# An adaLN block (linear attention and FP4 feed-forward): projection banks, the state product, the start in halves and the order at the seam

**Profile.** The page is one execution under the profiler, slowest core; times in us unless marked ns, Lnnn a source line. Parts: engine busy times, 40 slices in busy tenths (PEclk is TensorE's granted clock), DMA queues, the critical chain, the costliest instruction groups (busy, mean ns, idle before and its releaser), DMA issues.

```text
span 193.1 us, 3469 instructions; the slowest of 8 cores (188.1 to 193.1 us)
## 1 busy us (share of the span) xinstructions
PE 172.0 (89%) x1197; PEld 130.8 (68%) x1197; DVE 140.1 (73%) x349; ACT 101.3 (52%) x205; POOL 113.3 (59%) x160
## 2 busy tenths in 40 slices
PE   2989889999969998999989989698599999999784
PEld 2973555644757854578868868565488887888663
DVE  0479898873778672475877887797598899867871
ACT  2226979789868674362756365415134534333420
POOL 5397462698277846032474897568586876443540
PEclk9999999999996999999999999969969999999999
DMA  5999950000000000000000000000000000000010
GB/s 104 249 301 305 329 194 8 0 0 2 0 0 3 0 3 0 0 3 2 0 5 0 3 0 3 0 0 0 0 2 31 2 27 27 3 27 27 0 54 31
DMA packets 6677, 8.43 MB, mean 44 GB/s; under 512 B 514, under 2 KB 5506, under 8 KB 6660
## 3 DMA queue, kind: packets, MB, share of 16 engines
q1 hardware_dynamic: 6512, 8.19, 14.2%
q10 hardware_dynamic: 148, 0.01, 0.1%
HBM read 7.16 MB, written 1.05 MB: 42 GB/s over the span
## 4 chain that ended last, share of the span: by engine, by line
PE 48%; DVE 22%; ACT 10%; issue 9%; POOL 6%; DMA 3%; ACTq 0%; POOLq 0%; DVEq 0%
PE banks L985 14%; PE banks L1008 7%; PE banks L844 4%; PE banks L871 4%; PE banks L958 3%; DMA brow<-kv_bias 3%; PE banks L896 3%; PE banks L887 2%; ACT ex L617 2%; PE banks L919 2%; ACT ex L622 2%; DVE f_h L1295 2%; DVE f_hmax L1302 2%; POOL rstd L371 2%; ACT f_h L704 2%
## 5 line engine op out<-in xcount | busy, mean ns | idle before, releaser
L985 PE MATMUL banks<-guH,f_xqTH 128*128 128x512 f32 (+1 forms) x48 | 19.4, 404 | 3.2 <-DVE hqTL L1254 2.2
L427 POOL TENSOR_SCALAR_AFFINE_SELECT sT<-sT 128x1024 f32<-128x1024 f32 x8 | 8.8, 1095 | 18.1 <-ACT sT L657 18.0
L985 PE MATMUL banks<-guH,f_xqTL 128*128 128x512 f32 (+1 forms) x48 | 18.9, 393 | 0.0
L985 PE MATMUL banks<-guL,f_xqTH 128*128 128x512 f32 (+1 forms) x48 | 18.8, 391 | 0.0
L1008 PE MATMUL banks<-wdH,hqTH 128*128 128x256 f32 (+1 forms) x48 | 15.6, 324 | 1.8 <-DVE hqTL L1251 1.8
L813 PE MATMUL banks<-wqkv,hT 128*128 128x512 f32 x32 | 15.6, 609 | 1.2 <-ACT banks L599 0.9
L844 PE MATMUL banks<-hT,wqkv 128*128 128x512 f32 x32 | 15.1, 605 | 1.0 <-DVE phiT L1161 0.9
L460 POOL TENSOR_TENSOR f_ha<-f_ha,f_hnsc 128x704 f32<-128x704 f32 (+2 forms) x10 | 11.4, 1149 | 7.3 <-DVE f_ha L1288 7.0
L473 POOL TENSOR_TENSOR f_hv<-f_h,f_hr 128x704 f32<-128x704 f32 (+2 forms) x10 | 11.5, 1149 | 7.2 <-DVE f_hr L1308 7.2
L704 ACT ACTIVATE f_h<-banks 128x704 f32<-128x704 f32 x8 | 6.1, 758 | 17.3 <-PE banks L985 17.3
L1161 DVE SCALAR_TENSOR_TENSOR phiT<-banks,bqk,ex 128x512 f32<-128x512 f32 x8 | 6.0, 751 | 11.6 <-ACT ex L622 11.6
(11 more groups left out here) (172 smaller groups left out, 508.5 us busy)
## 6 DMA issues: line engine op xcount, KB each, us to landing
phiT<-x_first SPq DMA_DIRECT2D x2, 512.0 KB, 8.1
X<-x_own SPq DMA_DIRECT2D x2, 512.0 KB, 11.9
wmod_sb<-wmod SPq DMA_DIRECT2D x1, 1024.0 KB, 13.0
out<-X SPq DMA_DIRECT2D x8, 128.0 KB, 1.7
raw_d<-w_down SPq DMA_DIRECT2D x1, 704.0 KB, 11.4
raw_gu<-w_gate SPq DMA_DIRECT2D x1, 640.0 KB, 10.6
raw_gu<-w_up SPq DMA_DIRECT2D x1, 640.0 KB, 10.9
wmod_sb<-wmod SPq DMA_DIRECT2D x1, 512.0 KB, 7.8
```

The lines of the kernel that those rows point to most:

```text
L427: nc.gpsimd.affine_select(out=b, in_=b, compare_op=ALU.is_ge, fill=0.0, base=0, pattern=[[0, HPC], [1, P]], channel_multiplier=-1).then_in ...
L985: last = nc.tensor.matmul(banks[:, 3 * p + piece, 0:w], x[:, p, kc, :], g[:, kc, lo:lo + w], start=(n == 0), stop=(n == len(products) - 1))
```

**Starting point.**

| what | value |
|---|---|
| device time, median of 3 | 195.04 us (193.57 to 196.3) |
| the profiled execution: its time, span of its slowest core | 194.89 us, 193.1 us |
| spans of the 8 cores | 188.1 to 193.1 us, granted clock 0.999 to 0.973 |
| busy PE, DVE, POOL, ACT | 172.0, 140.1, 113.3, 101.3 us |
| first past projection starts | 14.50 us |
| gate/up product of tile 0: start, length | 119.22 us, 3.86 us |
| gate/up product of tile 1: start, length | 126.61 us, 5.62 us |

**Reference program.**

```python
mod = (silu(c) @ wmod).reshape(4, 6, 1, 256)           # sa, ca, ga, sb, cb, gb
h = layernorm(x) * (1 + ca) + sa                       # x: 4 x 2048 x 256
q, k = (elu(heads(h @ W.T + b)) + 1 for W, b in ((Wq, bq), (Wk, bk)))   # 16 heads of 16
v = heads(h @ Wv.T + bv)
kv, ks = cumsum(k (x) v, axis=token), cumsum(k, axis=token)
x = x + ga * (merge(q @ kv / (q . ks + 1e-6)) @ Wo.T + bo)
h = layernorm(x) * (1 + cb) + sb
# fp4(): blocks of 16 scaled by max|.|/6 and rounded to the E2M1 grid, then scaled back
g, u = fp4(h) @ fp4(w_gate).T, fp4(h) @ fp4(w_up).T    # 256 -> 704
x = x + gb * (fp4(silu(g) * u) @ fp4(w_down).T)        # 704 -> 256
```

**Change tried.**

- The eight numerator products of the running state (weights: a padded state of 128 columns per set of four heads, four products) become two products per tile, with the queries as weights and the state of 8 heads x 17 columns as moving data; they are added to the transposed numerators at the end of the slot, so the wait for the state moves there too.
- The own projections q1, k0, v1 and kt0 go to banks 0 and 2, the score banks that are free at that time; the past projections rotate over three banks, and the bias is put in two tiles ahead.
- The first four tiles of x are loaded, normalised, transposed and modulated in two halves. Small bias operations go from GpSimd to VectorE and from VectorE to ScalarE.
- At the seam the transpose of tile 1 for the gate/up product, with its split, stands ahead of tile 0's product; the last output product stands behind tile 1's, in bank 7; VectorE does slot 17's attention part behind its feed-forward part, and the second norm's shift is computed on GpSimd, which VectorE no longer waits for.
- Copies of whole gate/up weights get a buffer for each half of the contraction; the gain columns are computed three slots later.

```diff
-BIAS_FROM = 2
-WARM_UP, KEEP_WARM = 16, {"mod": 2, "xT1": 3}
+BIAS_FROM, KV_BANKS = 2, 3
+WARM_UP, KEEP_WARM = 20, {"mod": 2, "xT": 3}
...
-    start = [("mod",), ("front", 0, "xT0"), ("front", 0, "xT1"), ("bias",)]
-    late = {3: [("gain",)], 4: [("rows", 0)], 5: [("rows", 1)]}
+    start = [("mod",), ("front", 0, "xT0", 0), ("front", 0, "xT1", 0), ("bias",), ("front", 0, "xT0", 1), ("front", 0, "xT1", 1)]
+    late = {4: [("rows", 0)], 5: [("rows", 1)], 6: [("gain",)]}
...
-        common = (2, 3, 6, 7) if s < PAST - 1 else (6, 7)
+        common = (3, 6, 7) if s < PAST - 1 else (6, 7)
         if s == PAST - 1:
             common, turn = (2, 3, 0, 6, 7), 0
+        scored = {"q1": 2, "k0": 0, "v1": 2, "kt0": 0} if s > PAST else {}
         for job in order[s]:
-            if job[0] == "kv":
-                bank[job] = job[1] % 2
+            if job[0] == "front" and job[2] in scored:
+                bank[job] = scored[job[2]]
+                continue
+            if job in (("mT", TILES - 1), ("y", TILES - 1)):
+                bank[job] = {"mT": 6, "y": 7}[job[0]]
+                continue
+            if job[0] in ("kv", "bias"):
+                bank[job] = job[1] % KV_BANKS if job[0] == "kv" else BIAS_FROM
                continue
...
-        state = sb("state", [P, 2, SETS, RG, RW])
+        state = sb("state", [P, 2, DC, HPC, VE])
...
-        gu_whole = sb("gu_whole", [P, FF], stack=prep)
+        gu_whole = sb("gu_whole", [P, DC, FF], stack=prep)
...
-            load_x(0)
+            for half in range(2):
+                two = slice(2 * half, 2 * half + 2)
+                sp.dma_start(x_past[:, two, :], x_tiles[0][:, two, :]).then_inc((in_first, in_x[0])[half], 16)
...
+            def first_rstd(half):
+                two = slice(2 * half, 2 * half + 2)
+                pool.wait_ge(of_half("ve_ready", half), 1)
+                nc.gpsimd.tensor_tensor(rstd[:, 0, two], var_eps[:, 0, two], mhalf[:, 0:2], ALU.pow).then_inc(of_half("rstd_ready", half), 1)
...
+                if is_own(s - 3) and (s - 3) % 2:
+                    n = (s - 3 - PAST) // 2
+                    two = slice(2 * n, 2 * n + 2)
+                    pool.wait_ge(S["var1_ready"], n + 1)
+                    nc.gpsimd.tensor_tensor(rstd1[:, two], var_eps1[:], mhalf[:, 0:2], ALU.pow).then_inc(S["rstd1_ready"], 1)
+                    pool.wait_ge(S["rstd1_ready"], n + 1)
+                    nc.gpsimd.tensor_tensor(nmr1[:, two], nmean1[:], rstd1[:, two], ALU.mult).then_inc(S["nmr1_ready"], 1)
...
+            def biases():
+                nc.scalar.activation(bqk1[:], bqk, ACT.Copy, bias=1.0)
+                nc.scalar.activation(bqkn[:], bqk, ACT.Copy, scale=-1.0).then_inc(W["bqk_ready"], 1)
+                nc.scalar.activation(vext[:, :, :, :, DH:VE].rearrange("p a t h e -> p (a t) (h e)"),
+                                     flag.unsqueeze(1).broadcast_to([P, 2 * GT, HEADS]), ACT.Copy).then_inc(W["onecol_ready"], 1)
...
-                if BIAS_FROM <= s + 1 < PAST:
-                    if s + 1 == BIAS_FROM:
-                        bias_rows()
-                    bias_in(s + 1)
                 if s < PAST:
                     past_values(s)
+                if s == 0:
+                    bias_rows()
+                if BIAS_FROM < s + 2 < PAST:
+                    bias_in(s + 2)
+                if s == 0:
+                    first_modulate(1)
...
+                if T == 0:
+                    x_high(1)
...
-                if there(1):
-                    act.wait_ge(F["xT"], T + 2)
-                    after(act, F["gu"], T)
-                    nc.scalar.activation(xqTH[:, (T + 1) % 2], xT_ps[(T + 1) % 2], ACT.Copy).then_inc(F["xTH"], 1)
+                if there(1) and T != 0:
+                    x_high(T + 1)
...
+            def x_high(T):
+                act.wait_ge(F["xT"], T + 1)
+                after(act, F["gu"], T - 1)
+                nc.scalar.activation(xqTH[:, T % 2], xT_ps[T % 2], ACT.Copy).then_inc(F["xTH"], 1)
...
-                pe.wait_ge(S["state_ready"], u + 1)
                 if k == 0:
                     pe.wait_ge(S["vext_ready"], 2 * (u // GT) + 2)
                 if u == 0:
                     pe.wait_ge(W["q_ready"], FC)
                 after(pe, S["merged_ready"], u)
-                for j in range(SETS):
-                    nc.tensor.matmul(numT[:, j, :], state[:, u % 2, j].rearrange("p r e -> p (r e)"),
-                                     phiT[:, par, j * RG // HPC, k * P:(k + 1) * P],
-                                     start=(j == 0), stop=False, skip_group_check=True)
...
-                                            start=False, stop=(at == HEADS - 1), skip_group_check=True)
+                                            start=True, stop=True)
...
-                    last = nc.tensor.transpose(b[:, j * P:(j + 1) * P], numT_sb[:, j, :], ident[:])
+                    nc.tensor.matmul(b[:, j * P:(j + 1) * P], numT_sb[:, j, :], ident[:], is_transpose=True,
+                                     start=(j == 0), stop=False, skip_group_check=True)
+                pe.wait_ge(S["state_ready"], u + 1)
+                for ch in range(DC):
+                    last = nc.tensor.matmul(numer[:, HPC * ch:HPC * (ch + 1), 0:VE], phi_of(t)[:, ch, :],
+                                            state[:, u % 2, ch].rearrange("p h e -> p (h e)"),
+                                            start=False, stop=(ch == DC - 1), skip_group_check=True)
...
+                if t >= PAST:
+                    pe.wait_ge(S["state_ready"], t - PAST + 1)
...
+            def output_product(t):
+                u = t - PAST
+                b = take(BANK[("y", t)], (S["x1_ready"], u + 1))
+                pe.wait_ge(S["mergedT_ready"], u + 1)
+                if u == 0:
+                    pe.wait_ge(W["wo_ready"], 1)
+                for ch in range(DC):
+                    last = nc.tensor.matmul(b[:, 0:D], mergedT[:, u % 2, ch, :], woT[:, ch, :],
+                                            start=(ch == 0), stop=(ch == DC - 1))
+                last.then_inc(S["y_ready"], 1)
...
+                if 2 <= s <= PAST:
+                    add_state(s - 2)
+                if PAST <= s < TILES:
                     add_state(s - 1)
...
+                if is_own(s - 2) and s <= FFN_SLOT:
+                    output_product(s - 2)
...
+            def turn_x(T):
+                p = T % 2
+                if T < 2:
+                    take(3 * p, None)
+                pe.wait_ge(F["xq"], T + 1)
+                after(pe, F["h"], made(T - 2))
+                for ch in range(DC):
+                    last = nc.tensor.transpose(xT_ps[p][:, ch, :], xq[:, p, ch * P:(ch + 1) * P], ident[:])
+                last.then_inc(F["xT"], 1)
             def feed_forward(T):
                 def there(ahead):
                     return 0 <= T + ahead < OWN
+                if T == 0:
+                    turn_x(1)
...
+                if T == 1:
+                    output_product(TILES - 1)
+                if there(1) and T != 0:
+                    turn_x(T + 1)
...
+            def biases_low():
+                dve.wait_ge(W["kvbH_ready"], 1)
+                dve.wait_ge(W["consts"], 7)
+                nc.vector.tensor_tensor(kvb_rest[:], brow[:], kvbH[:], ALU.subtract).then_inc(W["kvb_step"], 1)
+                dve.wait_ge(W["kvb_step"], 1)
+                nc.vector.tensor_scalar(brow[:], kvbH[:], ident[0:2, 0:1], None, ALU.mult).then_inc(W["kvb_step"], 1)
+            def bias_parts():
+                dve.wait_ge(W["kvb_step"], 2)
+                nc.vector.scalar_tensor_tensor(out=kvb_parts[:], in0=kvb_rest[:], scalar=ident[0:2, 1:2], in1=brow[:],
+                                               op0=ALU.mult, op1=ALU.add).then_inc(W["kvb_parts_ready"], 1)
...
+            def first_stats(half):
+                two = slice(2 * half, 2 * half + 2)
+                dve.wait_ge((in_first, in_x[0])[half], 16)
+                for k in range(2 * half, 2 * half + 2):
+                    nc.vector.bn_stats(bnst[:, k, :], x_of(k)).then_inc(S["bn_ready"], 1)
+                dve.wait_ge(S["bn_ready"], 2 * half + 2)
+                for k in range(2 * half, 2 * half + 2):
+                    last = nc.vector.bn_aggr(mv[:, 0, k, :], bnst[:, k, :])
+                last.then_inc(of_half("stats_ready", half), 1)
+                dve.wait_ge(of_half("stats_ready", half), 1)
+                nc.vector.tensor_scalar(var_eps[:, 0, two], mv[:, 0, two, 1], LN_EPS, None, ALU.add).then_inc(of_half("ve_ready", half), 1)
...
+                        nc.vector.tensor_scalar(nmean1[:], mv1[:, :, 0], -1.0, None, ALU.mult)
...
-                if is_own(s - 3) and (s - 3) % 2:
-                    n, two = (s - 3 - PAST) // 2 + 1, slice(s - 4 - PAST, s - 2 - PAST)
-                    dve.wait_ge(S["rstd1_ready"], n)
```

(84 more changed lines are left out.)

100 lines of the change are left out of this document (37 added, 63 removed).

**Outcome.** Change in run time: -4.3%.

The changed kernel takes 186.61 us (median of 4, 185.68 to 187.36), the kernel before in the same rounds 195.38 us (193.57 to 196.3). The ratio is 0.9569, 95% interval 0.9467 to 0.9671: 8.8 us or 4.3% less. The profiled execution took 186.21 us, its slowest core spans 184.5 us, and PE is busy for 166.5 us of it. Executions in which a die ran at a lower clock are left out of every time given here, so that the runs with the own banks and with two past banks put back have one time each (189.0 and 187.73 us) and are read by their traces.

The account below looks back on a forecast made before the run. It took the kernel as bound by TensorE, busy 172.0 of 193.1 us. Gains 2.6 + 3 + 1 + 0.9 + 0.5 = 8.0 us, less 0.8 us: 195.0 - 7.2 = 187.8 us, range 184.5 to 191.5.

Parts of the forecast that it names:

- the terms for them, products and banks: Own tiles: 2.6 us from the shorter state product and 0.9 us from no longer waiting for a bank.
- its terms give 4: Seam and the stage behind it: 3 us of PE waits removed and 1 us for the lower clock after gaps.
- its term gives 0.5: Start in halves: first projection about 1 us earlier than 14.50 us, half of it surviving, so 0.5 us.
- the 0.8 us set aside for new waits among the banks: Whole kernel: 0.8 us subtracted from the 8.0 us gain for new waits among the re-ordered banks.
- weighed 2.6 us for eight tiles: State product in own tiles: 0.89 us becomes some 0.47 us, 3.4 us in all, or 1.8 us at 0.66 us; 2.6 us summed.
- 0.9 us of waiting for a bank: Own projections: they lose 0.9 us of waiting for a bank, counted whole as gain.
- both causes are removed: Seam and stage behind: causes of PE's 2.2 us wait on hqTL and 1.5 us on mergedT both go; 3 us taken.
- 1 us for the clock: Seam: 1 us more gained from the lower clock following gaps; tile 1's product took 5.62 us, tile 0's 3.86.
- The second cause: Stage behind the seam: the output product ahead of tile 1's gate/up makes PE wait 1.5 us on mergedT.
- part of the gap only moves there: Seam: tile 0's hidden values still need about 9.5 us to their transposes, ahead of tile 2's product, so part stays.
- the first step: Start: loading in halves brings the first projection forward from 14.50 us by about 1 us.
- the surviving half: Start: half of the first projection's gain of about 1 us survives, 0.5 us in the sum.

**Why the prediction was right in its time, and which steps were not.**

The forecast was 187.8 us, 7.2 us below the kernel before; measured were 186.61 against 195.38 us, 8.8 us. It is the sum of terms that missed on both sides, so part of its closeness is luck. On the slowest core of each profiled execution the own tiles lost 5.9 us where the terms for them, products and banks, give 3.5; the seam lost 4.4 us where its terms give 4; the start gained nothing (first scores at 57.1 and 57.2 us) where its term gives 0.5; and the end took 1.6 us longer, at a lower clock (0.72 from 172 to 178 us), in place of the 0.8 us set aside for new waits among the banks.

**The main cause.** Three parts carry the gain, each measured by putting it back alone and reading the stages of eight cores: the own projections in the free score banks (3.0 us), the state product in four passes instead of eight (2.3 us), and the second norm's shift on GpSimd (2.9 us: 1.9 in the own tiles, 1.0 at the seam). These do not add up, since waits and work hide each other. In the own tiles the three make 7.2 us, but a typical core went only from 61.3 to 56.0 us. At the seam, the stretch from the first to the fourth gate/up product, it went from 24.2 to 22.2 us, twice what the shift alone gives back. The rest, up to the measured 8.8 us, lies in the slowest core against the typical one: in the profiled execution before, the slowest core took 26.5 us for the seam where the others took 24.2 us. Its product for tile 1, which stood behind waits of PE of 1.5 and 0.5 us, ran 5.62 us with part of it at the lower of the clock's two levels (1.2 instead of 2.4 GHz; granted 0.59 from 126 to 130 us), and from 138 to 146 us it was granted about 0.8.

**The state product: right in kind, a little small in effect.** The forecast took 0.47 us for it after 0.89 us, which is what the trace shows (0.48 us), and weighed 2.6 us for eight tiles. Put back alone, the old product costs 2.3 us in the own tiles and takes the kernel to 189.4 us. It costs 0.4 us in a slot where PE is full (5.75 against 5.36 us) and nothing in the slot in which PE waits for a bank or for another engine (12.23 against 12.33 us).

**The banks: mis-sized threefold.** The step that counted "0.9 us of waiting for a bank" took one row of waits for the price. With only the banks put back PE waits 1.8 us for phiT and 1.1 us for vext in slots 10 and 11, where the last group's own projections stand, and the own tiles take 3.0 us more. These two slots took 24.73 us before and 22.02 us after; with the old product alone put back they took 22.35 us, and with the old banks alone 25.05 us. So the banks are worth 2.4 us beside the eight-pass product and 3.0 us beside the four-pass one, and the shorter product without new banks would have gained nothing there. The recorded wait was small in the kernel before because the eight-pass product stood between two projections and hid part of the bank's turn.

**The seam: one cause right, the other small by itself.** The forecast said of the wait on hqTL (the split of tile 0's hidden values) and of the wait on mergedT (ahead of the last output product) that "both causes are removed", and gave 3 us and 1 us for the clock. The first holds. The norm's shift, an operation of 0.16 us here, stood in VectorE's program behind GpSimd's power, and the split that PE needed stood behind the shift. VectorE on the slowest core before:

```profile
138.09 0.16 DVE L1239 SCALAR_TENSOR_TENSOR nmr<-mv,rstd 128x2 f32<-128x2 f32 x1 [2.18 <-POOL rstd L432]
138.16 0.55 DVE L1251 TENSOR_TENSOR hqTL<-banks,hqTH 128x384 fp32r<-128x384 f32 x1
138.63 0.55 DVE L1254 TENSOR_TENSOR hqTL<-banks,hqTH 128x384 fp32r<-128x384 f32 x1
```

and after:

```profile
128.97 0.15 DVE L1311 TENSOR_SCALAR var_eps<-mv 128x2 f32<-128x2 f32 x1
129.04 0.54 DVE L1322 TENSOR_TENSOR hqTL<-banks,hqTH 128x384 fp32r<-128x384 f32 x1
129.51 0.54 DVE L1325 TENSOR_TENSOR hqTL<-banks,hqTH 128x384 fp32r<-128x384 f32 x1
```

With this one operation back on VectorE the kernel took 188.67 us, and it cost more in the own tiles (1.9 us) than at the seam (1.0 us), which the forecast, going by the one long wait, had not seen. The Trainium skill, "TensorE: Matmul & The Clock Gate", section "Architectural detail: the array is 16× 32×32, not 1× 128×128", says that ACT and DVE queues are strict FIFO. The trace agrees: the inputs of both hqTL operations were written by 134.54 us, and they start at 138.16 us, 0.07 us after the shift that had waited 2.18 us.

The second cause did little once the first was gone. With transpose, split, output product and VectorE's parts in their old order and the shift left on GpSimd the kernel took 187.3 us (ratio 0.9629, interval 0.9527 to 0.973), not to be told from the changed one. Tile 1's gate/up product does start right behind tile 0's, at 117.3 instead of 126.6 us, but then PE stands for 3.2 us until tile 0's hidden values are ready; its clock over the stretch from 122 to 130 us was 0.79 on the slowest core. The forecast named this ("part of the gap only moves there"); nearly all of it did. With order and shift both put back the kernel took 192.0 us and the stages lost 4.1 us, where the two alone lose 0.2 and 2.9 us: about 1 us appears only when both are there, or comes from GpSimd's power, which that run alone put back behind a mask. The rest of the 5.4 us is on the slowest cores: in the traced execution two ran at a clock of 0.81 from 144 us to the end, and another took 26.6 us for the seam at a clock of 0.60 in tile 1's product. Three untraced executions were as long with no core's mean clock below 0.973, so the long spell is not the reason for the time; where it came from was not settled.

**The start: the first step right, the surviving half not shown.** The first past projection comes at 12.9 instead of 14.4 us, and at 12.3 to 12.8 us in five other kernels with the same start; the forecast had about 1 us. The first scores came at 57.2 against 57.0 us, and at 56.1 to 56.7 us in those five: 0 to 0.9 us, with one trace of the kernel before to compare with. So the 0.5 us of the forecast are neither shown nor excluded. Counted from the product with the modulation weights, which waits for a load in most traces (up to 1.7 us) and starts at 8.6 to 9.7 us, nothing is left: the scores follow it by 47.2 us before and by 47.3 us or more after. What took the gain back is VectorE's program. The halves put a wait for the second half's transposes ahead of the block maxima of the first two units of weights, so that the second unit's stand 5.2 to 5.9 us behind the first projection instead of 3.6 us (medians). The scores follow these second maxima by 38.4 us on 45 of the 48 cores of the six kernels with this start (by 39.0 us before). Whether the weights' FP4 preparation itself holds that pace, or work beside it in the same program, no run separates: with only the first unit's maxima moved ahead of the modulation the distance stayed at 38.4 us, and the 185.8 us of that kernel are not to be told from 186.61 us.

**New waits: 0.8 us expected, none found that costs.** PE waits 1.7 us for a bank held by sb_row and 0.9 us for one held by cb_row, in the stretch ahead of the scores. With the common pool's fourth bank given back and two banks for the past projections, that stretch took 1.2 us longer, and on the one core that kept its full clock 43.5 us, as with three banks at best (43.6 us).

**What to carry to other kernels.**

A small operation that waits for another engine costs what stands behind it in its own engine's program. Here it paid to put it on the engine that makes its input, where it took 0.20 to 0.44 us (on VectorE it had taken 0.15 us and more). A recorded wait for a buffer can be far below what the buffer is worth once the work that hid it is taken away (0.9 us recorded, 3.0 us measured); here work removed from a full engine and banks added paid best together. Parts put back one at a time need not add up to the whole, so two that share a wait are worth a run together. Before moving the head of a stage forward, look at what the other engines' programs put behind it: here the projections started 1.5 us earlier and the scores did not, as operations of VectorE had been put behind a wait. Before a stage is called faster, compare it with every other run that left it alone.

**What the runs showed of the hardware.**

The granted clock differed between the cores of one execution of the same program. With the order at the seam and the norm's shift both put back it was 0.81 on core 0 from 144 us to the end, while PE was busy all the time up to 170 us (6.00 of 6 us from 144 to 150 us), and 1.00 on core 2 in the same stretch (5.82 of 6 us from 144 to 150 us). It cost core 0 about 2.7 us between the gate/up products of tile 3 and tile 7 (32.1 against 29.4 us). With two banks for the past projections, PE was busy for 5.0 of 7 us up to 20 us on core 3, at 1.00, and was granted 0.51 in the next 7 us; core 4 kept 1.00 after much the same. A median over the cores' lengths of a stage told changes of 0.4 us apart, where the time of the slowest core varied by 1.7 us from execution to execution of the changed kernel. That holds only behind the start: the median time of the first scores went from 56.1 to 57.2 us between kernels with the same start.
